# Value projections in the output projection's bank

## What was changed

The fills of values go to `psY` and those of keys and queries stay in `psM`. A fill waits only for the reading of the last use of its own bank, and the first output projection waits for the reading of the last values.

```diff
@@ -253,6 +253,17 @@
     M_HEADS = [use for use in M_ORDER if use[0] != "v"]
+    V_USES = [use for use in M_ORDER if use[0] == "v"]
+
+    def bank_m(use):
+
+        return psY[:] if use[0] == "v" else psM[:]
+
+    def before_m(use):
+
+        same_bank = V_USES if use[0] == "v" else M_HEADS
+        n = same_bank.index(use)
+        return same_bank[n - 1] if n > 0 else None
...
@@ -605,7 +616,7 @@
-            nc.vector.tensor_copy(v_sb[:, st, half * HV:(half + 1) * HV], v_of(psM[:])).then_inc(v_read_dve, 1)
+            nc.vector.tensor_copy(v_sb[:, st, half * HV:(half + 1) * HV], v_of(bank_m(use))).then_inc(v_read_dve, 1)
...
@@ -799,7 +810,7 @@
-            nc.scalar.activation(v_sb[:, st, half * HV:(half + 1) * HV], v_of(psM[:]), ACT.Copy).then_inc(v_read_act, 1)
+            nc.scalar.activation(v_sb[:, st, half * HV:(half + 1) * HV], v_of(bank_m(use)), ACT.Copy).then_inc(v_read_act, 1)
...
@@ -1064,6 +1075,8 @@
         def project_o(g):
+            if g == 0:
+                pe.wait_ge(*read(V_USES[-1]))
             pe.wait_ge(o_lo_done, g + 1)
...
@@ -1080,8 +1093,9 @@
                 if i in M_AT:
-                    pe.wait_ge(*read(M_ORDER[M_ORDER.index(M_AT[i]) - 1]))
-                    fill_m(M_AT[i])
+                    if (last := before_m(M_AT[i])) is not None:
+                        pe.wait_ge(*read(last))
+                    fill_m(M_AT[i], bank_m(M_AT[i]))
```

## The computation

```python
Q = jnp.einsum('bse,hec->bhsc', X, Wq) + bq[None, :, None, :]
K = jnp.einsum('bse,hec->bhsc', X, Wk) + bk[None, :, None, :]
V = jnp.einsum('bse,hed->bhsd', X, Wv) + bv[None, :, None, :]
Q1, Q2 = (Q[..., :d], Q[..., d:])
K1, K2 = (K[..., :d], K[..., d:])
A1 = jnp.einsum('bhqd,bhkd->bhqk', Q1, K1) * s
A2 = jnp.einsum('bhqd,bhkd->bhqk', Q2, K2) * s
P = jax.nn.softmax(A1, axis=-1) - lam * jax.nn.softmax(A2, axis=-1)
O = jnp.einsum('bhqk,bhkd->bhqd', P, V)
Ocat = jnp.transpose(O, (0, 2, 1, 3)).reshape(O.shape[0], O.shape[2], -1)
Y = Ocat @ Wo + bo
...
x = x + 0.5 * _L0_ffn_ref(_layernorm(x, axis=-1), ...)
x = x + _L0_attn_ref(_layernorm(x, axis=-1), ...)
x = x + 0.5 * _L0_ffn_ref(_layernorm(x, axis=-1), ...)
```

## Baseline

| | |
|---|---|
| time, median of 3 runs | 332.83 us |
| the profiled execution's own span, slowest core | 330.9 us |
| spans of the 8 cores | 329.6 to 330.9 us |
| granted TensorE clock, all cores | 0.999 to 1.000 |
| TensorE busy | 317.0 us, 96% |
| VectorE busy | 261.7 us, 79% |
| ScalarE busy | 260.6 us, 79% |
| GpSimd busy | 221.9 us, 67% |

### Its profile

How to read it: one execution, slowest core, us unless ns; L and a number is a source line. 1 busy time by engine, 2 the same in 40 slices (tenths; PEclk the granted TensorE clock), 3 DMA queues, 4 the chain that set the end, 5 groups by cost and what they waited for, 6 DMA issues and landing times.

```text
span 330.9 us, 5251 instructions; the slowest of 8 cores (329.6 to 330.9 us)
## 1 busy us (share of the span) xinstructions
PE 317.0 (96%) x1660; PEld 215.4 (65%) x1660; DVE 261.7 (79%) x499; ACT 260.6 (79%) x574; POOL 221.9 (67%) x207
## 2 busy tenths in 40 slices
PE   8999999999888999999999999999899999999995
PEld 8688788887545555555555555555457788888884
DVE  3877699886789898899988889888895766666663
ACT  2878798884689997999999899899983477777762
POOL 2545677993099796999999898879971445555510
PEclk9999999999999999999999999999999999999999
DMA  6484866430000030000110000000000003333000
GB/s 172 131 226 116 205 165 155 123 95 3 0 2 2 0 95 3 0 2 0 53 46 0 0 2 1 1 2 0 2 0 2 2 0 97 93 95 97 3 0 33
DMA packets 21533, 16.74 MB, mean 51 GB/s; under 512 B 3289, under 2 KB 17410, under 8 KB 21506
## 3 DMA queue, kind: packets, MB, share of 16 engines
q1 hardware_dynamic: 21506, 16.41, 18.6%
HBM read 16.14 MB, written 0.26 MB: 50 GB/s over the span
## 4 chain that ended last, share of the span: by engine, by line
PE 81%; DVE 11%; ACT 4%; POOL 2%; issue 1%; DVEq 0%; POOLq 0%
PE psA L1002 13%; PE psA L35 9%; PE psO L1028 9%; PE psA L36 8%; PE psA L39 8%; PE psT L1019 8%; PE psY L35 5%; PE psY L39 5%; PE psY L36 5%; DVE neg_max L613 3%; PE psM L35 3%; PE psT L879 2%; DVE e L620 2%; PE psM L39 2%; PE psM L36 2%
## 5 line engine op out<-in xcount | busy, mean ns | idle before, releaser
L613 DVE TENSOR_REDUCE neg_max<-psA 128x1 f32<-128x512 f32 x128 | 82.0, 682 | 10.5 <-PE psA L1002 10.0
L810 ACT ACTIVATE e<-psA,neg_max 128x512 f32<-128x512 f32 x128 | 87.5, 697 | 3.1 <-DVE neg_max L613 2.8
L545 DVE TENSOR_TENSOR e<-psA,e 128x512 f32<-128x512 f32 (+1 forms) x68 | 44.9, 660 | 34.0 <-ACT e L748 30.0
L452 POOL TENSOR_TENSOR e<-e 128x512 f32<-128x512 f32 x48 | 63.3, 1318 | 5.6
L748 ACT ACTIVATE e<-psA 128x512 f32<-128x512 f32 (+1 forms) x68 | 38.9, 573 | 21.8 <-PE psA L39 19.5
L446 POOL TENSOR_SCALAR e<-e,recips 128x512 f32<-128x512 f32 x48 | 42.2, 879 | 18.6 <-DVE recips L617 18.5
L817 ACT ACTIVATE room<-psT 128x512 f32<-128x512 f32 x60 | 36.6, 611 | 9.1 <-PE psT L1019 8.7
L1019 PEld LDWEIGHTS psT<-ident,e 128*128 128x128 f32 x240 | 25.2, 140 | 21.9 <-issue 20.1
L1019 PE MATMUL psT<-ident,e 128*128 128x128 f32 x240 | 39.3, 286 | 0.1
L424 POOL TENSOR_TENSOR wd_lo<-raw_d,wd_hi 128x512 fp32r<-128x512 f32 x15 | 20.3, 1352 | 28.2 <-ACT wd_hi L732 28.2
L1002 PEld LDWEIGHTS psA<-k_hi,q_hi 64*128 64x128 f32 x128 | 12.0, 183 | 34.2 <-issue 17.8
(11 more groups left out here) (198 smaller groups left out, 735.7 us busy)
## 6 DMA issues: line engine op xcount, KB each, us to landing
raw_g<-in_L_ffn_Wg_dram SPq DMA_DIRECT2D x16, 256.0 KB, 2.7
raw_u<-in_L_ffn_Wu_dram SPq DMA_DIRECT2D x16, 256.0 KB, 3.3
raw_d<-in_L_ffn_Wd_dram SPq DMA_DIRECT2D x16, 256.0 KB, 5.3
room<-in_L_attn_Wq_dram SPq DMA_DIRECT2D x4, 256.0 KB, 8.4
room<-in_L_attn_Wk_dram SPq DMA_DIRECT2D x4, 256.0 KB, 7.9
room<-in_L_attn_Wv_dram SPq DMA_DIRECT2D x2, 256.0 KB, 6.0
room<-in_L_attn_Wo_dram SPq DMA_DIRECT2D x2, 256.0 KB, 5.8
x_a<-in_L_attn_X_dram SPq DMA_DIRECT2D x2, 128.0 KB, 3.0
```

Source lines behind the costliest of these rows:

```text
L452: nc.gpsimd.tensor_tensor(e1[:, i % E1], e1[:, i % E1], e2[:, i % E2], ALU.add).then_inc(probs_pool, 1)
L545: nc.vector.tensor_tensor(hid[:, g % 2, at], psU[g % 2][:, at], gate[:, g % 2, at], ALU.mult).then_inc(hid_done, 1)
L613: nc.vector.tensor_reduce(neg_max[:, i % E1, n:n + 1], psA[i % 2][:, n], axis=AX_X, op=ALU.max, negate=True).then_inc(max_done, 1)
L810: nc.scalar.activation(e, psA[i % 2][:, n], ACT.Exp, bias=neg_max[:, i % E1, n:n + 1], accum_out=sums[:, i % E1, n:n + 1]).then_inc(exp_do ...
```

## Measured

Run time went down by 1.2%.

The changed kernel takes 328.96 us (median, 328.81 to 329.06) against 332.91 us for the kernel before in the same comparison: a ratio of 0.9883, 95% interval 0.9871 to 0.9895, or 3.9 us faster.

What follows compares the result with a forecast made beforehand. The prediction took VectorE to hold the pace between 100 and 120 us, and three quarters of its 2.2 us idle for scores as gain: 332.8 - 1.6 = 331.2 us, from 330.0 to 332.7 us in 8 cases of 10.

Steps and rivals of the forecast that it cites:

- seven waits: Slots 0 to 15: TensorE idle 3.2 + 0.9 us for low parts; nearly all go except slot 0's 1.08 us.
- some 3.0 us: First sixteen slots of attention: the part of TensorE's idle time that can go with the waits for low parts.
- there VectorE holds the pace: Between 100 and 120 us: VectorE, busy 9.81 and 8.98 of 10 us, sets the pace, so not all gain arrives.
- three quarters taken of 2.2 us: Share of VectorE's idle time expected back, 1.6 us; ScalarE and the maxima in series keep a part.
- VectorE's idle time before scores, 2.2 us: Three waits at the start and end of the stretch: the time an earlier TensorE gives back.
- a TensorE that arrives earlier waits for exponentials instead: Between 100 and 120 us: an earlier TensorE waits for VectorE's exponentials, so part of the 3.0 us is lost.
- the gain stays won: From 130 us on TensorE is nearly always busy, so what is won by then is kept.
- The way to a slower kernel: VectorE's 0.55 us scaling stretched two or three times more often beside GpSimd: 333.8 us; slower by over 0.2%: 0.08.

## Afterwards

### Why the prediction named the right waits and saw less than half of their worth

The main cause of the measured 3.9 us is that fills of values (TensorE's projections of values into a PSUM bank) no longer wait until VectorE has written the low part of the key or query filled a slot earlier. With the values in the other bank but that wait kept, the kernel took no less than before (ratio 1.0018, interval 1.0000 to 1.0037), and the stretch from the first fill in slot 0 to the turning of slot 12's probabilities, done in slot 16, was 40.68 us again, against 36.85 us in the changed kernel. All gains "in the stretch" below are of this one.

- **Which waits go was right.** The prediction said that TensorE stands idle for low parts in seven waits in slots 0 to 15, that all but the one in slot 0 would go, and that nothing is added. Only that one is left, 1.09 us, and the other half of the decoupling, keys and queries behind the reading of values, is worth at most 0.3 us: with it undone the kernel took 329.20 us, against 328.96 us.
- **One step that failed is the size of the waits, "some 3.0 us".** It added the idle time printed for TensorE's matmuls. These are drawn with an overlap, so a late start shows only where it exceeds the overlap: two of the eight late fills had no idle time printed at all. From start to start, against the shortest distance between the same two operations, they were late by 4.83 us. The Trainium skill ("Perfetto Trace Analysis", section "Tensor Engine Instruction (MATMUL, LD_WEIGHTS)") says that the end of a matmul in a profile is an estimate from its size; the trace agrees as far as it goes, with a next operation starting 0.41 us into a group of turns drawn 0.66 us long.
- **The step that set the number, and failed, is "there VectorE holds the pace", and with it the three quarters taken of 2.2 us.** The forecast gain of 1.6 us was worked out from VectorE's idle time alone, and not from the 3.0 us. VectorE's 9.81 of 10 busy microseconds were read as a limit on throughput. But in the whole stretch it was busy for only 36.81 of 40.68 us, and once the value fills were free it ran the same 69 operations in 36.85 us. With its scaling and mixing cut from 512 to 64 columns in these slots (8.2 us of work down to 4.1) the kernel before gained only 1.2 us in the stretch, and fills were still late by 3.63 us; the same cut gained the changed kernel nothing. VectorE was one member of a loop: low part, value fill, scores, maxima, next low part. In this loop every member delayed the others, and in one window of 10 us VectorE looked full. What VectorE's own time does cost goes through the low part: with GpSimd's work cut, so that no operation of VectorE was stretched, late starts fell by 1.42 us and the stretch by as much.
- **Counting only VectorE's idle time before scores, 2.2 us, missed what it loses elsewhere.** All its idle time in the stretch was 3.9 us before and 1.5 us after, 2.4 us less. Its time for scalings and mixes also fell by 0.7 us, from 8.2 to 7.5, as they were held up less. The other 0.7 us of the 3.8 is busy time too, and no single operation became that much shorter; that it lies in short delays between operations drawn overlapping, as with TensorE, is likely but not shown.
- **That a TensorE that arrives earlier waits for exponentials instead was right, but this is small.** Scores now start 1.48 us late in all instead of 0.41. This 1.1 us is the whole discount that the 4.83 us needed, while the forecast lay 1.4 us below its 3.0.
- **That the gain stays won was right.** From slot 16 to the last slot both kernels take the same within about 0.1 us.
- **The way to a slower kernel did not come.** It needed VectorE's operations to be stretched more often. They were stretched at other places, but less in all (a scaling of 1.02 us, a scaling and a mix of 1.38 us each; 7.5 us of scalings and mixes in the stretch against 8.2), and with the value fills free this delayed nothing: with GpSimd's work cut, so that nothing was stretched there, the changed kernel took 328.90 us, within 0.1 us of the time with it.

### What to carry to other kernels

Size a wait on TensorE from start to start, against the shortest distance between the same two operations elsewhere in the trace, and not by the idle time printed before a matmul; the latter was 3.0 us of 4.8 here. A busy share of 98% on an engine does not prove that it sets the pace: ask whether its operations stand in a loop with the wait that goes, and then expect the loop to shorten by nearly the whole wait, less what the next limit in line takes. When tiles of two kinds take turns in one PSUM bank, the kind with the slow reader delays the other; a bank that is idle at the time takes this apart, and here it cost nothing.

### What the runs showed of the hardware

An operation of VectorE that works in SBUF beside GpSimd can take three times its time. The scaling took 0.55 us at its shortest and 1.60 us at the worst, and even cut to 64 columns once 1.39 us, as against 0.31; with GpSimd's operations cut, all six scalings in these slots took 0.55 us. The Trainium skill ("SBUF — State Buffer", section "SBUF: two separate sides") says that the two share one pair of ports, held by one of them for a whole instruction. The trace agrees as far as it goes: beside the scaling of 1.60 us that began at 104.00 us GpSimd made an addition from 104.04 us on in its usual 1.29 us, and the scaling ended 0.27 us after it, though it is drawn as the first to start. Not expected was how much the place of such a hold-up matters. 2.0 us of it cost the changed kernel nothing, while a cast that took 1.51 instead of 0.50 us and a scaling behind it that took 0.87 instead of 0.58 us, ahead of a low part that TensorE waits for, made TensorE wait for 0.94 us, and from slot 16 to the last slot the kernel took 0.6 us longer than without them.
